# The second attention block on the first block's score scheme: split float32r scores, maxima folded into the product, five engines' orders over four rounds

## What was changed

Only the second block, its share of the weights, and the interleaving with the feed-forward change. Scores go over to the first block's scheme: high and low halves of queries and keys in stacks of 64 rows for a head, two heads to a product; the channel queries (`ca`) against keys blocked by GpSimd; maxima split, turned and loaded by DMA into spare rows; the scores taken again turned; exponentials of four heads at once, with the sum of the exponentials as one more column of the values. Numerators are turned back to rows, divided there, and turned again for the output product. The small branch's values are multiplied with `Wout` ahead of time (`v2w`), so that it joins as a third product in the output's accumulation. The steps after the weighted values trail over two further rounds, so an example spans four.

```diff
-LA, LB = 100, 60
+LA, LB = 80, 80
...
-LAST_ON_VECTOR = (0, 2)
...
+        def split_max(j):
+            pool.wait_ge(s_reduced, 4 * (j + 1))
...
+            pool.tensor_copy(parts[:, 0, :], negmax[:, j % 2, :]).then_inc(parts_ready, 1)
...
+        def place_keys(j):
...
+            pool.tensor_tensor(k1B[:, :, :], k1d[0:CAK, j % K_BUFS, :].bitcast(F32).unsqueeze(1).broadcast_to(shape),
+                               own.unsqueeze(2).broadcast_to(shape), ALU.mult).then_inc(k1B_ready, 1)
...
+        def maxima(j):
...
+            sp.wait_ge(mT_ready, j + 1)
+            sp.wait_ge(qB_loaded[j % 2], loads(j, 2 * 16))
+            for s in range(2):
+                to = qB[3 * DL + s:3 * DL + s + 1, j % 2, :, :, :].rearrange("p g r n -> p (g r) n").bitcast(F32)
+                sp.dma_start(to, mT[2 * HL * s:2 * HL * s + HL, j % 2, :]).then_inc(max_loaded[j % 2], 16)
...
-            for m in (2 * c, 2 * c + 1):
-                at = 128 * (m % 2)
-                last = act.activation(p[0:rows, u, c, at:at + cols], S[c % 2][0:rows, at:at + cols], ACT.Exp,
-                                      bias=negmax[0:rows, m:m + 1], accum_out=sums[0:rows, u, m:m + 1])
...
+            rows, cols = (NE, 4 * N) if n < 2 else (N, 4 * C)
+            act.activation(pT[0:rows, f % RING, 0:cols], T[f % 2][0:rows, 0:cols], ACT.Exp, scale=scale).then_inc(p_ready, 1)
...
+            if n < 2:
+                for g in (2 * n, 2 * n + 1):
+                    last = pe.matmul(S[n % 2][:, 256 * (g % 2):256 * (g % 2) + 256], qd[:, j % 2, g, :],
+                                     kB[:, j % 2, g, :, :].rearrange("p r n -> p (r n)"), start=True, stop=True)
             else:
-                for s in range(S2):
-                    last = pe.matmul(bank[:, 128 * s:128 * s + NE], qk[:, u, T2 * s:T2 * s + N],
-                                     kB[:, u, r, NE * s:NE * s + NE], start=True, stop=True)
+                heads = slice(4 * (n - 2), 4 * (n - 2) + 4)
+                last = pe.matmul(S[n % 2][0:C, :], cad[:, j, :], k1B[:, heads, :].rearrange("p r n -> p (r n)"),
+                                 start=True, stop=True)
...
-        def turn_p(i, t):
...
+        def scores_turned(j, n):
...
+            if n == 0:
+                pe.wait_ge(max_loaded[j % 2], loads(j, 2 * 16))
+            if n == 2:
+                pe.wait_ge(max1_loaded[j % 2], loads(j, 2 * 16))
+            if n < 2:
+                for g in (2 * n, 2 * n + 1):
+                    last = pe.matmul(T[f % 2][0:NE, 256 * (g % 2):256 * (g % 2) + 256], kd[:, j % K_BUFS, g, :],
+                                     qB[:, j % 2, g, :, :].rearrange("p r n -> p (r n)"), start=True, stop=True)
+            else:
+                heads = slice(4 * (n - 2), 4 * (n - 2) + 4)
+                last = pe.matmul(T[f % 2][:, 0:4 * C], k1d[:, j % K_BUFS, :],
+                                 caB[:, j % 2, heads, :].rearrange("p r n -> p (r n)"), start=True, stop=True)
...
         def order(i, at):
+            at(scores, i + 1, 0)
             if i == -1:
...
+                between(pe, 0)
+            at(scores_turned, i, 0)
+            at(scores, i + 1, 1)
+            at(turn_num1, i - 1)
+            at(scores_turned, i, 1)
+            at(scores, i + 1, 2)
+            at(turn_stack_at, i + 2, K_PART)
...
+            at(weighted, i, 0)
+            at(turn_p2, i - 2)
+            at(scores, i + 1, 3)
...
+            at(turn_hs1, i - 1)
+            at(scores_turned, i, 2)
+            at(turn_stack_at, i + 2, Q_PART)
+            at(turn_x_at, i + 3)
             at(weighted, i, 1)
...
+            at(turn_max, i + 1)
+            at(scores_turned, i, 3)
+            at(scores2, i - 1)
+            at(turn_stack_at, i + 2, K1_PART)
             at(weighted, i, 2)
+            at(turn_num, i)
+            at(kv_at, i + 3)
+            at(weighted, i, 3)
+            at(project_at, i + 3)
+            at(project_out, i - 2)
+            at(turn_hs, i)
...
+            at(result, i - 3)
```

More of the change, by code:

```diff
@@ L830, in tensor_values @@
         pe.wait_ge(attn.x_ready, J)
[L831 to L834, removed]
+        for t in range(2):
+            last = pe.matmul(VALUES[0:LA, 256 * t:256 * t + 256], W.piece("wvca", C)[:, LA * t:LA * t + LA],
+                             ca32[:, :, :, :].rearrange("p b n t -> p (b n t)"), start=True, stop=True)
         last.then_inc(v2_done, 1)
@@ L1100, in second_block @@
     scale = DL ** -0.5
+    K_PART, Q_PART, K1_PART = range(3)
     def stages(order, first_stage, last_stage):
@@ L1109, in stages, with loads @@
             order(i, at)
[L1111 to L1123, removed]
+    def loads(j, each):
+        return each * (j // 2 + 1)
@@ L1125, in p2_rows, with parted, headed, sync_start @@
+    def parted(stack, slots):
+        return stack[:, :, 0:3 * DL].rearrange("p n (k d) -> p n k d", d=DL)[:, :, slots, :]
+    def headed(ap):
+        return ap.rearrange("p (n d) -> p n d", d=DL).unsqueeze(2)
     def p2_rows(i):
         return slice(32 * (i % 4), 32 * (i % 4) + 32)
+    def sync_start(sp):
+        sp.wait_ge(attn.t_done, 5 * J)
+        sp.dma_start(ca_raw, d["ca"]).then_inc(ca_loaded, 16)
     def sync(sp):
-        sp.wait_ge(zeroed, 2)
-        for r in range(4):
-            sp.dma_start(caq[32 * r + DL:32 * r + DL + CA, :, r, :], d["ca"]).then_inc(caq_loaded, 16)
@@ L1134, in sync, with key_blocks @@
-        for i in range(B):
-            sp.wait_ge(y_ready, i + 1)
-            sp.dma_start(out[i], yt[:, i % 2, :]).then_inc(stored[i % 2], 16)
+        def key_blocks(j):
+            sp.wait_ge(turned_copied, 3 * j + K_PART + 1)
+            if j >= 2:
+                sp.wait_ge(s_done, 4 * (j - 2) + 2)
+            else:
+                sp.wait_ge(kB_blank, 2)
+            for s in range(2):
+                rows = slice(SLOT * s, SLOT * s + SLOT)
+                sp.dma_start(kB[rows, j % 2, :, s, 0:NE].bitcast(F32), kd[rows, j % K_BUFS, :, :].bitcast(F32))\
+                  .then_inc(kB_loaded[j % 2], 16)
@@ new lines, in query_blocks @@
+        def query_blocks(j):
+            sp.wait_ge(turned_copied, 3 * j + Q_PART + 1)
+            if j >= 2:
+                sp.wait_ge(t_done, 4 * (j - 2) + 2)
+            else:
+                sp.wait_ge(qB_blank, 2)
+            for s in range(2):
+                rows = slice(SLOT * s, SLOT * s + SLOT)
+                sp.dma_start(qB[rows, j % 2, :, s, :].bitcast(F32), qd[rows, j % 2, :, :].bitcast(F32))\
+                  .then_inc(qB_loaded[j % 2], 16)
+        def maxima(j):
+            sp.wait_ge(mT_ready, j + 1)
+            sp.wait_ge(qB_loaded[j % 2], loads(j, 2 * 16))
+            for s in range(2):
+                to = qB[3 * DL + s:3 * DL + s + 1, j % 2, :, :, :].rearrange("p g r n -> p (g r) n").bitcast(F32)
+                sp.dma_start(to, mT[2 * HL * s:2 * HL * s + HL, j % 2, :]).then_inc(max_loaded[j % 2], 16)
@@ new lines, in maxima1, with store, order @@
+        def maxima1(j):
+            sp.wait_ge(mT_ready, j + 1)
+            sp.wait_ge(caB_ready, j + 1)
+            for s in range(2):
+                to = caB[CAK + s:CAK + s + 1, j % 2, :, :].bitcast(F32)
+                sp.dma_start(to, mT[2 * HL * s + HL:2 * HL * s + 2 * HL, j % 2, 0:C]).then_inc(max1_loaded[j % 2], 16)
+        def store(j):
+            sp.wait_ge(y_ready, j + 1)
+            sp.dma_start(out[j], yt[:, j % 2, :]).then_inc(stored[j % 2], 16)
+        def order(i, at):
+            at(key_blocks, i + 2)
+            at(maxima, i + 1)
+            at(query_blocks, i + 2)
+            at(maxima1, i + 1)
+            at(store, i - 3)
@@ new lines, in blank_queries, with scalar_ca, vector_ca @@
+    def blank_queries(act, u):
+        act.wait_ge(attn.t_done, 5 * J)
+        for g in range(PAIRS // 2):
+            last = act.activation(qB[:, u, 2 * g:2 * g + 2, :, :].rearrange("p g r n -> p (g r) n"),
+                                  M.zero[:, :].unsqueeze(2).broadcast_to([128, 4, N]), ACT.Copy)
+        last.then_inc(qB_blank, 1)
+    def scalar_ca(act):
+        act.wait_ge(ca_loaded, 16)
+        act.activation(cad[:, :, :], ca_raw, ACT.Copy).then_inc(ca_high, 1)
+    def vector_ca(dve):
+        dve.wait_ge(ca_high, 1)
+        low = slice(32, 64)
+        dve.tensor_tensor(cad[low], ca_raw[low], cad[low].bitcast(F32), ALU.subtract).then_inc(ca_ready, 1)
@@ new lines, in scalar, with exps, copy_num, copy_num1 @@
+    def scalar(act, first_stage, last_stage):
+        def exps(j, n):
+            f = 4 * j + n
+            act.wait_ge(t_done, f + 1)
+            if f >= RING:
+                act.wait_ge(pv_done, f - RING + 1)
+            elif f < 2:
+                act.wait_ge(ca_ready, 1)
+            rows, cols = (NE, 4 * N) if n < 2 else (N, 4 * C)
+            act.activation(pT[0:rows, f % RING, 0:cols], T[f % 2][0:rows, 0:cols], ACT.Exp, scale=scale).then_inc(p_ready, 1)
+        def copy_num(j):
+            act.wait_ge(pv_done, 4 * j + 2)
+            if j >= 1:
```

(236 more changed lines are left out.)

670 lines of the change are left out of this document (317 added, 353 removed).

## What the kernel has to compute

```python
def mha(q, k, v):            # 8 heads of 20: softmax(q k^T / sqrt(20)) v, heads joined
    ...
enc, ca = ctx[:, :116], ctx[:, 116:]
hs     = mha(x @ Wq, enc @ Wk, enc @ Wv)                       # 128 queries, 116 keys
ca_q1  = einsum('btc,th->bch', ca, Wq_ca)[:, indices]          # 96 channels, spread over 128 rows
ca_hs1 = mha(ca_q1, x, x)                                      # 96 distinct queries, 128 keys
ca_hs2 = mha(ca_hs1 @ Wq, ca @ Wk_ca, ca @ Wv_ca)              # 4 keys: the "small branch"
out    = (hs + ca_hs2) @ Wout + b_out + x
```

## Baseline

| | |
|---|---|
| time, median of 3 runs | 321.35 us (320.69 to 321.55) |
| profiled execution | 322.12 us, span of its slowest core 320.4 us |
| spans of the eight cores | 315.3 to 320.4 us |
| TensorE busy | 281.2 us, 88% of the span |
| VectorE, ScalarE, GpSimd busy | 179.8, 184.5, 122.7 us |
| first and last result of the second block | start at 244.9 and 318.0 us |

### Its profile

How to read it: one execution, slowest core, us unless ns; L and a number is a source line. 1 busy time by engine, 2 the same in 40 slices (tenths; PEclk the granted TensorE clock), 3 DMA queues, 4 the chain that set the end, 5 groups by cost and what they waited for, 6 DMA issues and landing times.

```text
span 320.4 us, 7016 instructions; the slowest of 8 cores (315.3 to 320.4 us)
## 1 busy us (share of the span) xinstructions
PE 281.2 (88%) x2240; PEld 195.4 (61%) x2240; DVE 179.8 (56%) x512; ACT 184.5 (58%) x581; POOL 122.7 (38%) x318
## 2 busy tenths in 40 slices
PE   0066789999999999999898889999999999999995
PEld 0034455566666666665455568688777787787673
DVE  4142656566677666667773452233566666665773
ACT  8015246566666677665565541326787786777771
POOL 3366242345555666645543375022033033033000
PEclk9999779999999999999999999999999999999997
DMA  3923554545554433334420000000000000000000
GB/s 97 239 78 84 124 107 95 122 117 126 129 128 88 85 76 74 75 73 92 84 47 4 0 0 8 0 0 3 1 2 12 0 13 10 3 11 12 0 13 24
DMA packets 28005, 18.10 MB, mean 56 GB/s; under 512 B 2912, under 2 KB 26336, under 8 KB 27968
## 3 DMA queue, kind: packets, MB, share of 16 engines
q1 hardware_dynamic: 27968, 17.64, 24.9%
HBM read 6.16 MB, written 0.66 MB: 21 GB/s over the span
## 4 chain that ended last, share of the span: by engine, by line
PE 61%; POOL 11%; DVE 9%; issue 7%; DMA 6%; SPq 3%; ACT 1%; POOLq 0%; DVEq 0%; ACTq 0%
PE bank L1426 5%; PE bank L1423 5%; PE bank L1439 4%; PE bank L695 4%; DMA X<-in_x 4%; PE bank L1025 3%; DVE negmax_a L565 3%; PE bank L722 3%; PE bank L1476 3%; PE bank L684 3%; PE bank L711 2%; PE bank L750 2%; PE bank L1398 2%; PE bank L1509 2%; PE bank L1397 2%
## 5 line engine op out<-in xcount | busy, mean ns | idle before, releaser
L565 DVE TENSOR_REDUCE negmax_a<-bank 128x4 f32<-128x512 f32 (+1 forms) x80 | 53.4, 670 | 27.5 <-PE bank L695 26.7
L498 ACT ACTIVATE pT_a<-bank 128x512 f32<-128x512 f32 (+1 forms) x80 | 47.8, 599 | 25.7 <-PE bank L711 25.7
L1211 ACT ACTIVATE p_l<-bank,negmax_l 128x116 f32<-128x116 f32 (+1 forms) x128 | 44.7, 355 | 7.7 <-DVE negmax_l L1277 6.6
L490 ACT ACTIVATE turned_a<-bank 128x512 fp32r<-128x512 f32 (+1 forms) x48 | 24.9, 529 | 33.0 <-PE bank L684 33.0
L1277 DVE TENSOR_REDUCE negmax_l<-bank 96x2 f32<-96x256 f32 (+1 forms) x64 | 26.2, 410 | 28.4 <-PE bank L1423 15.4
L695 PE MATMUL bank<-kB_a,turned_a 128*128 128x512 f32 x80 | 40.3, 510 | 1.1 <-DVE negmax_a L565 1.1
L722 PE MATMUL bank<-pT_a,vpad_a 128*32 128x128 f32 (+1 forms) x640 | 33.9, 285 | 0.2 <-DVE a_a L581 0.2
L711 PE MATMUL bank<-qB_a,turned_a 128*128 128x512 f32 (+1 forms) x80 | 29.6, 403 | 0.9 <-DMA qB_a<-mT_a 0.9
L722 PEld LDWEIGHTS bank<-pT_a,vpad_a 128*32 128x32 f32 (+1 forms) x640 | 12.7, 108 | 21.3 <-issue 16.6
L1211 ACT ACTIVATION_READ_ACCUMULATOR p_l<-bank,negmax_l 128x1 f32 (+1 forms) x128 | 25.1, 196 | 0.0
L1158 POOL COPY xpad_l<-X 128x160 f32<-128x160 f32 x8 | 2.6, 320 | 53.2 <-PE bank L1476 53.2
(11 more groups left out here) (181 smaller groups left out, 645.7 us busy)
## 6 DMA issues: line engine op xcount, KB each, us to landing
kB_a<-turned_a SPq DMA_DIRECT2D x64, 80.0 KB, 2.3
qB_a<-turned_a SPq DMA_DIRECT2D x64, 80.0 KB, 2.2
last_pack_sb<-in_last_pack SPq DMA_DIRECT2D x4, 340.0 KB, 3.9
ff_pack_sb<-in_ff_pack SPq DMA_DIRECT2D x4, 320.0 KB, 3.8
VEC<-in_vectors SPq DMA_DIRECT2D x1, 640.0 KB, 13.7
out<-yt_l SPq DMA_DIRECT2D x8, 80.0 KB, 1.6
qB_a<-mT_a SPq DMA_DIRECT2D x32, 10.0 KB
self_pack_sb<-in_self_pack SPq DMA_DIRECT2D x1, 480.0 KB, 7.5
```

Of the source, the lines that this page charges most:

```text
L490: act.activation(blocks.turned[:, j % T_BUFS, a:b, :], bank[:, 0:128 * (b - a)].rearrange("p (g n) -> p g n", n=N), ACT.Copy).then_inc(tur ...
L498: act.activation(pT[0:keys(j), n % RING, :], T[n % 2][0:keys(j), :], ACT.Exp, scale=scale).then_inc(p_ready, 1)
L565: dve.tensor_reduce(negmax[:, j % 2, 4 * g:4 * g + 4], src, AX.X, ALU.max, negate=True).then_inc(s_reduced, 1)
L1211: last = act.activation(p[0:rows, u, c, at:at + cols], S[c % 2][0:rows, at:at + cols], ACT.Exp, bias=negmax[0:rows, m:m + 1], accum_out=su ...
```

## Measured

New time over old: 0.969, so faster.

The changed kernel takes 313.8 us (median of 4 runs, 310.6 to 316.5) against 321.45 us; the ratio is 0.969 (95% interval 0.963 to 0.975), which is 10.1 us on 321.45. So the change is faster, by about half of the 19.6 us that were forecast.

What follows compares the result with a forecast made beforehand. TensorE was taken to set the pace in the second block; 321.35 us before, less 21.6 for eight shorter rounds, plus 2 for the deeper pipeline's last rounds, gave 301.8, predicted as 302 us, range 293 to 313.

Steps and rivals of the forecast that it cites:

- The rounds: Second block, TensorE: 106 records a round become about 82 at much the same rate, so 12 us become about 9.3.
- the new score products: Second block, TensorE: twelve float32r products a round over 3,840 columns cost some 2.7 us, where the old scores cost 4.9.
- The other engines: Second block: ScalarE and VectorE at 6.5 to 7 us a round, GpSimd under 5, all fitting in 9.3 us.
- the maxima's loop: Second block: GpSimd, turn, copy and DMA before the next exponentials set 12.5 us a round, about 327 us; slower 0.08.
- The end: Last rounds, where one example's chain runs alone: the deeper pipeline gives back perhaps 2 us.
- eight rounds of saving: Second block: eight rounds, each 2.7 us shorter, save some 21.6 us.

## Review

### Why the forecast had the direction right and the size double

**The rounds: right.** The forecast counted TensorE's instruction records, 106 a round before and about 82 after, at an unchanged 0.113 us each, and said 9.3 us a round for 12.0. From the first to the eighth example's first score product, seven rounds, the kernel before took 84.0 us on every core and the changed one 66.4 to 67.5 us, 9.5 to 9.6 us a round; with TensorE held at full clock it was 66.2 us, 9.5 a round. This is the main cause of the 10.1 us gained. That the new score products cost 3.5 us a round and not the 2.7 us forecast did not show in the round, because the count of records carried the sum, and the rate of records stayed: 175 in 20 us after, 176 before.

**The other engines: right.** The fear that the maxima's loop through GpSimd, a turn (a transpose), a copy and a DMA would set the round was not borne out. Between 240 and 280 us TensorE waited named waits of 3.2 us in all, none of them for that DMA, and ScalarE and VectorE were busy 13.57 and 11.80 of 20 us. Outside of that stretch TensorE waited for it twice on the core that ended last, 0.9 us at the second block's start and 1.2 us in its end.

**The end: the step that failed.** The forecast took eight rounds of saving, 8 x 2.7 = 21.6 us, and gave "perhaps 2 us" back for the deeper pipeline. Only seven rounds lie ahead of the last example's scores; the eighth's saving would have had to come out of the end, which was thus forecast to get 0.7 us shorter. From the eighth example's first score product to the end it took 19.7 to 20.3 us before and 24.8 to 31.1 us after. On the slowest core that is 10.9 us given back, out of 16.6 us that the rounds had saved. The measured 311.4 us still lies within the forecast's range of 293 to 313 us, near its upper end. The runs split the loss in two:

- *The clock.* With 20 small products of the identity put where TensorE waits, five or six in each of the last two full rounds and four or five in each of the two trailing ones, the granted clock stayed at 1.00 and the end took 23.9 to 25.0 us. With ten more such products at the hand-over from the feed-forward to the second block in both kernels, adding those of the end brought the time from a ratio of 0.967 (0.965 to 0.970) to 0.956 (0.953 to 0.959), 3.7 us, after paying for themselves. So the largest single part of the 9.5 us that were missing is that TensorE's clock falls to 0.50 in the end; on the slowest core that was 29.0 - 23.9 = 5.1 us of its end in the execution with the hand-over's products alone, and 31.1 - 23.9 = 7.2 us in that of the unaltered kernel. What leads to it is the emptier schedule: in the last two full rounds no new example's projections and turns fill the waits. One core with 2.77 of 4 us busy fell to 0.50 and stayed there to the end; another, at 2.73 to 3.30, kept the full clock until 296 us; why one and not the other is not shown. The forecast had no term for the clock; the kernel before kept 1.00 on its slowest core up to 316.8 us, 3.6 us ahead of its end. The Trainium skill, "TensorE: Matmul & The Clock Gate", section "HAM oscillation — how this bites in real kernels", describes a kernel whose TensorE waits for DMA between bursts, falls back to half clock and starts the next burst slow. The traces agree on the price, though their waits are mostly not for a DMA: in the same 10 us of one execution a core at a mean clock of 0.63 put through 70 records and one at 1.00 put through 90.
- *The depth.* With the clock at 1.00 throughout, the end is still 3.8 us longer than before. Of these, 0.9 us are the price of the small products themselves: from the eighth example's first score product to its last weighted values it took 13.2 us with them and 12.3 us without, both at full clock. Leaving out the small branch of the last example (the softmax over four keys), and seven of the small products with it, shortened the end by 2.9 us, to 21.0 us. By the timeline those products can have held up the branch by 0.9 us, so some 2.0 us are the branch's, while TensorE's records for it come to 1.4 us by count: the rest is waiting in its chain. The change puts the branch's weighted values last in a round, where they had been first, and lets a division, three turns, a second softmax and the output product trail behind; from the last weighted values to the last result it is 8.2 us, small products included, where it was 3.6. So the branch's chain hangs behind the end; that running the branch first would mend it was not tried.

The account of stretches, for the slowest core: rounds 16.6 us less, end 10.9 us more, span 320.4 to 314.7 us. With the clock held: rounds 17.8 us less, end 3.8 us more, and the measured ratio of 0.956 is 14.2 us less. The 5.4 us that are then left to the forecast's 19.6 us are about these 3.8 us of the end (depth and the small products), the 0.7 us by which the end was to get shorter (the eighth round's 2.7 us less the 2 us allowed), and 7 x 2.7 - 17.8 = 1.1 us by which the rounds stayed above 9.3 us.

**The hand-over: no effect shown on the time.** The clock falls as well where the feed-forward hands over to the second block, on all cores (0.66 to 0.91 between 220 and 230 us). Ten products at its waits held it at 1.00 and took 0.2 to 2.9 us off the seven rounds, but the ratio stayed at 0.967 against 0.968. The end took it back: its median over the cores was 29.0 us, where two executions of the unaltered kernel had 26.7 and 27.9, because the clock was lower there: five of its cores had a mean of 0.62 in the end, where one and four cores of those two executions had 0.62 or less. With the end's clock held, the same ten products moved the ratio from 0.957 to 0.956, within both intervals.

### What to carry to other kernels

Count a saving per round only for the rounds that lie between the first and the last example's same step; cost the fill and the end by themselves, step by step, and look at which chain of an example starts last in its round (starting the longest one first was not tried here). Read the granted clock wherever a deeper pipeline leaves TensorE with less to do: at half clock the same instructions took up to 7 us longer here, on some cores and not on others, and the slowest core sets the time. A few idle products in the waits (20 in all, about 0.2 us each) held the clock in the profiled executions and more than paid for themselves; in one of their eight runs, which has no trace, a core's mean clock still fell to 0.947.

### What the runs showed of the hardware

The clock fell without a long wait: on the core that lost most, the longest wait of a TensorE product that the trace names in its end stretch was 1.2 us (for the DMA of the maxima), and between 284 and 288 us, ahead of the fall at 289.6 us, TensorE was busy for 2.77 us. In the execution with products at the hand-over alone, one core fell at 282.6 us with no wait over 0.6 us in the 7 us before, and another with the same waits kept its clock for 11 us more. Products of the identity with itself, nearly all zeros, were enough to hold it. With the clock held, the ends of the eight cores, which had differed by 6 us, agreed within 0.1 us, so the scatter between the cores' ends was the clock's.
